# Token group 3 loaded whole and multiplied in plain fp32, with every block of work placed anew

## The edit

`PLAIN` becomes (0, 3): group 3 is loaded whole by SyncE's queue into the tile slot that group 0 used, once group 0's product is done, and is multiplied in plain fp32. `BY_DMA` shrinks from groups 3 to 7 to groups 4 to 7. All tables of places have new numbers; the seven filler matmuls (`WARM_AT`) move from place 1038 to 1027. A bank is now released by `h2_ready` and `xc_ready` together.

```diff
@@ -25,60 +25,61 @@
 GROUP_AT = dict(
...
-    turn=(209, 353, 433, 577, 705, 833, 1009, 1017),
...
-    hidden=(241, 371, 497, 625, 755, 865, 1014, 1020),
...
-    gates=(-1, 385, -1, 642, -1, 897, -1, 1023),
...
-    cast=(-1, -1, -1, 1, 3, 7, 14, 20),
...
-    add1=(-1, -1, -1, 6, 11, 18, 24, 35),
...
+    turn=(113, 289, 482, 545, 689, 849, 1010, 1017),
...
+    hidden=(161, 369, 497, 625, 721, 881, 1014, 1020),
...
+    gates=(-1, 385, -1, 642, -1, 945, -1, 1023),
...
+    cast=(-1, -1, -1, -1, 2, 4, 6, 19),
...
+    add1=(-1, -1, -1, -1, 9, 13, 24, 28),
 )
...
 ITEM_AT = dict(
...
-    conv=(449, 450, 593, 721, 723, 817, 1011, 1015, 1021, 1026, 1028, 1033),
-    mix=(451, 465, 594, 722, 724, 818, 1012, 1016, 1024, 1027, 1030, 1035),
...
-    keep=(29, 31, 40, 53, 55, 65, 81, 92, 96, 98, 100, 104),
...
-    turn=(609, 641, 753, 898, 1010, 1018, 1025, 1029, 1032, 1036, 1039, 1042),
...
-    product=(643, 754, 945, 1013, 1019, 1022, 1031, 1034, 1037, 1040, 1041, 1043),
...
+    conv=(465, 466, 562, 690, 753, 851, 1011, 1015, 1022, 1025, 1029, 1036),
+    mix=(481, 498, 563, 691, 785, 853, 1012, 1016, 1024, 1028, 1030, 1038),
...
+    keep=(28, 31, 38, 51, 58, 63, 76, 87, 90, 93, 97, 101),
...
+    turn=(561, 641, 833, 850, 1009, 1018, 1021, 1031, 1033, 1037, 1039, 1042),
...
+    product=(657, 817, 852, 1013, 1019, 1026, 1032, 1034, 1035, 1040, 1041, 1043),
...
-TXT_AT = dict(turn=337, hidden=354, gates=369, stats=4, uv=12, norm=10, move=13, relu=16, sigmoid=18, rstd=2)
+TXT_AT = dict(turn=241, hidden=273, gates=305, stats=3, uv=12, norm=9, move=11, relu=13, sigmoid=17, rstd=1)
...
-WARM_AT = {1038: 7}
+WARM_AT = {1027: 7}
...
-PLAIN = 1
-BY_DMA = 3
+PLAIN = (0, 3)
+CHIP = (1, 2)
+FIRST_AFTER = 2
@@ -267,7 +268,10 @@
...
-        x_loaded = [[sem(f"x_loaded{g}_{n}") for n in range(len(LOADS[g]) - 1)] for g in range(BY_DMA)]
+        WHOLE = sorted(PLAIN + CHIP)
+        SPLIT = [g for g in range(GROUPS) if g not in PLAIN]
+        BY_DMA = [g for g in SPLIT if g not in CHIP]
+        x_loaded = {g: [sem(f"x_loaded{g}_{n}") for n in range(len(LOADS[g]) - 1)] for g in WHOLE}
...
@@ -354,15 +358,28 @@
...
+        def x_slot(g):
+            return WHOLE.index(g) % X_SLOTS
+
+        def ring(g):
+            return SPLIT.index(g) % RING
+
+        def wait_ring(eng, g):
+
+            if SPLIT.index(g) >= RING:
+                eng.wait_ge(tok_done, SPLIT[SPLIT.index(g) - RING] + 1)
+
         def load_x(eng, g, n):
             k = slice(LOADS[g][n], LOADS[g][n + 1])
+            if WHOLE.index(g) >= X_SLOTS:
+                eng.wait_ge(tok_done, WHOLE[WHOLE.index(g) - X_SLOTS] + 1)
             src = x[g - 1, :, k, :] if g else x0[k, :, :].rearrange("k p t -> p k t")
-            eng.dma_start(x_sb[:, g % X_SLOTS, k, :], src).then_inc(x_loaded[g][n], 16)
...
@@ -380,6 +397,9 @@
...
+            for g in WHOLE[X_SLOTS:]:
+                load_x(sp, g, 0)
+                load_x(sp, g, 1)
...
@@ -432,18 +452,17 @@
...
             def load_high(g):
-                if g == BY_DMA:
-                    pool.wait_ge(x_loaded[BY_DMA - 1][0], 16)
-                if g >= PLAIN + RING:
-                    pool.wait_ge(tok_done, g - RING + 1)
+                if g == BY_DMA[0]:
+                    pool.wait_ge(x_loaded[FIRST_AFTER][0], 16)
+                wait_ring(pool, g)
                 for n, k in enumerate(HALF_KC):
-                    nc.gpsimd.dma_start(x_high[:, g % RING, k, :], x[g - 1, :, k, :]).then_inc(high_loaded[g % RING][n],
...
@@ -894,37 +916,39 @@
...
             def tok(g, kc):
-                if g < PLAIN and kc in LOADS[g]:
+                if g in PLAIN and kc in LOADS[g]:
                     pe.wait_ge(x_loaded[g][LOADS[g].index(kc)], 16)
                 if g == 0:
                     pe.wait_ge(w_tok_ready, kc + 1)
                 if g >= 4 and kc == 0:
 
                     b, half = divmod(g - 4, HALVES)
-                    pe.wait_ge(h2_ready, ITEMS_PER_B * b + (half + 1 if half < HALVES - 1 else half + 2))
-                if g < PLAIN:
+                    read = ITEMS_PER_B * b + (half + 1 if half < HALVES - 1 else half + 2)
+                    pe.wait_ge(h2_ready, read)
+                    pe.wait_ge(xc_ready, read)
+                if g in PLAIN:
                     for t in range(2):
-                        last = nc.tensor.matmul(h_of(g)[:, t, :], x_sb[:, g % X_SLOTS, kc, t * P:(t + 1) * P], w_tok[:, kc, :],
+                        last = nc.tensor.matmul(h_of(g)[:, t, :], x_sb[:, x_slot(g), kc, t * P:(t + 1) * P], w_tok[:, kc, :],
                                                 start=(kc == 0 and t == 0), stop=(kc == KC - 1),
                                                 skip_group_check=True)
...
@@ -1089,6 +1113,7 @@
...
                 if place in WARM_AT:
                     pe.wait_ge(xnT_ready, GROUPS)
+                    pe.wait_ge(gate_ready, B)
                     keep_warm(xt_ps[:, 0:P], WARM_AT[place])
```

More of the change, by code:

```diff
@@ L27 @@
 GROUP_AT = dict(
-    stats=(2, 6, 13, 23, 31, 40, 50, 57),
-    rstd=(0, 4, 8, 15, 21, 32, 41, 44),
-    norm=(4, 12, 21, 34, 46, 58, 71, 76),
-    turn=(209, 353, 433, 577, 705, 833, 1009, 1017),
-    move=(6, 15, 27, 36, 49, 61, 73, 79),
-    hidden=(241, 371, 497, 625, 755, 865, 1014, 1020),
-    relu=(9, 19, 37, 42, 60, 66, 78, 83),
-    sums=(10, 15, 27, 32, 44, 49, 60, 64),
-    gates=(-1, 385, -1, 642, -1, 897, -1, 1023),
-    sigmoid=(-1, 22, -1, 44, -1, 68, -1, 85),
-    gated=(-1, 10, -1, 22, -1, 40, -1, 52),
@@ L39 @@
[L39 to L47, removed]
-    cast=(-1, -1, -1, 1, 3, 7, 14, 20),
-    negate0=(-1, -1, -1, 11, 20, 26, 43, 50),
-    add0=(-1, -1, -1, 5, 9, 13, 23, 30),
-    negate1=(-1, -1, -1, 14, 23, 35, 45, 56),
-    add1=(-1, -1, -1, 6, 11, 18, 24, 35),
+    stats=(0, 8, 15, 21, 31, 39, 49, 57),
@@ new lines @@
+    rstd=(0, 3, 7, 11, 21, 27, 34, 44),
+    norm=(2, 12, 22, 30, 44, 55, 67, 75),
+    turn=(113, 289, 482, 545, 689, 849, 1010, 1017),
+    move=(5, 15, 26, 35, 46, 61, 72, 78),
+    hidden=(161, 369, 497, 625, 721, 881, 1014, 1020),
+    relu=(7, 19, 36, 41, 56, 65, 77, 81),
+    sums=(7, 16, 22, 32, 38, 52, 59, 63),
+    gates=(-1, 385, -1, 642, -1, 945, -1, 1023),
+    sigmoid=(-1, 21, -1, 43, -1, 68, -1, 83),
+    gated=(-1, 8, -1, 23, -1, 39, -1, 48),
+    high=(23, 24, 45, 52, 69, 70, 85, 86),
@@ new lines @@
+    low=(18, 19, 34, 40, 55, 56, 67, 68),
+    mid=(8, 16, 29, 37, 48, 66, 73, 82),
+    tap0=(6, 13, 26, 30, 41, 51),
+    tap2=(11, 14, 27, 33, 46, 54),
+    chip_high0=(-1, 1, 6, -1, -1, -1, -1, -1),
+    chip_high1=(-1, 4, 10, -1, -1, -1, -1, -1),
+    chip_low0=(-1, 2, 5, -1, -1, -1, -1, -1),
+    chip_low1=(-1, 4, 10, -1, -1, -1, -1, -1),
+    cast=(-1, -1, -1, -1, 2, 4, 6, 19),
+    negate0=(-1, -1, -1, -1, 14, 20, 34, 50),
+    add0=(-1, -1, -1, -1, 5, 10, 16, 26),
+    negate1=(-1, -1, -1, -1, 18, 25, 42, 53),
@@ L53 @@
+    add1=(-1, -1, -1, -1, 9, 13, 24, 28),
 )
 ITEM_AT = dict(
-    put=(-1, -1, 33, -1, -1, 57, -1, -1, 82, -1, -1, 94),
-    conv=(449, 450, 593, 721, 723, 817, 1011, 1015, 1021, 1026, 1028, 1033),
-    mix=(451, 465, 594, 722, 724, 818, 1012, 1016, 1024, 1027, 1030, 1035),
-    stats=(20, 21, 29, 38, 39, 45, 58, 63, 65, 69, 73, 77),
-    rstd=(12, 25, 29, 31, 36, 37, 48, 51, 56, 58, 64, 70),
-    centre=(28, 30, 39, 52, 54, 62, 77, 86, 90, 91, 97, 101),
-    keep=(29, 31, 40, 53, 55, 65, 81, 92, 96, 98, 100, 104),
@@ L63 @@
-    scale=(24, 25, 34, 42, 43, 48, 61, 66, 70, 72, 75, 79),
-    round=(16, 17, 27, 34, 39, 46, 49, 54, 61, 62, 66, 68),
-    lscale=(19, 26, 38, 43, 45, 53, 57, 59, 60, 63, 69, 71),
-    turn=(609, 641, 753, 898, 1010, 1018, 1025, 1029, 1032, 1036, 1039, 1042),
-    ints=(41, 51, 64, 70, 74, 80, 87, 93, 95, 99, 102, 103),
-    product=(643, 754, 945, 1013, 1019, 1022, 1031, 1034, 1037, 1040, 1041, 1043),
-    out=(33, 41, 53, 59, 62, 68, 74, 76, 78, 80, 81, 82),
-    fin=(28, 33, 42, 47, 50, 55, 65, 67),
-)
@@ L73 @@
-TXT_AT = dict(turn=337, hidden=354, gates=369, stats=4, uv=12, norm=10, move=13, relu=16, sigmoid=18, rstd=2)
-RHS_AT = dict(turn=370, low=0, round=11, out=14, fold=22, fold_low=55, high=0, fold_high=63)
+    put=(-1, -1, 33, -1, -1, 60, -1, -1, 79, -1, -1, 92),
+    conv=(465, 466, 562, 690, 753, 851, 1011, 1015, 1022, 1025, 1029, 1036),
+    mix=(481, 498, 563, 691, 785, 853, 1012, 1016, 1024, 1028, 1030, 1038),
+    stats=(20, 23, 29, 36, 42, 47, 58, 62, 65, 70, 72, 77),
+    rstd=(12, 15, 18, 32, 33, 35, 45, 50, 55, 58, 64, 67),
@@ new lines @@
+    centre=(27, 32, 39, 49, 57, 64, 74, 84, 89, 94, 96, 99),
+    keep=(28, 31, 38, 51, 58, 63, 76, 87, 90, 93, 97, 101),
+    scale=(24, 28, 35, 43, 48, 50, 61, 66, 71, 74, 75, 79),
+    round=(14, 17, 25, 30, 37, 40, 47, 51, 56, 60, 61, 65),
+    lscale=(20, 22, 36, 38, 42, 43, 49, 53, 57, 63, 66, 68),
+    turn=(561, 641, 833, 850, 1009, 1018, 1021, 1031, 1033, 1037, 1039, 1042),
+    ints=(40, 47, 59, 62, 71, 80, 88, 91, 95, 98, 100, 102),
```

(75 more changed lines are left out.)

## The program it belongs to

```python
h = einsum('bhid,oi,od->bho', x, weighted_sum, weight)     # token layer: x is (4, 512, 256, 4)
h = concatenate([h, txt], axis=1)                          # (4, 589, 256)
a = layernorm(h)
gate = sigmoid(relu(a @ gate_w1 + gate_b1) @ gate_w2 + gate_b2)
glob = gate * (a @ U_w) * cumsum(a @ V_w, axis=1)
h = h + conv3(a, conv_w) + glob @ out_w + out_b            # conv3: three taps along the sequence, per channel
q, s = int8_rows(layernorm(h))                             # absmax of each row / 127
qr, sr = int8_cols(rhs)
return h + (q @ qr) * s * sr
```

## Where the time went without the edit

| what | value |
|---|---|
| times of the runs | 97.6, 99.67, 99.58 us; median 99.58 us |
| profiled execution | time 97.6 us, span 97.5 us |
| PE, DVE, ACT, POOL busy | 89.4, 79.8, 75.5, 60.6 us |
| PE's granted clock | full speed in all 40 slices |
| queue q0 (x_high, x_low) | 10.49 MB, 47.5% of 16 DMA engines' span |
| queue q1 (x_sb and others) | 6.47 MB, 21.4% |
| x_low<-x_dram, issue to landing | x10, 512 KB, 7.8 us |
| x_sb<-x_dram, issue to landing | x4, 512 KB, 9.2 us |
| L541, ScalarE negates half a group | x10, 1062 ns |

### One profiled run, no edit

One profiled execution on the slowest core, in us unless ns is written; L12 is line 12 of the kernel. 1 busy time (PEld: TensorE's weight loads), 2 busy tenths in 40 slices (PEclk: granted clock), 3 DMA queues, 4 the chain that ended last, 5 costly groups with the idle time before them and its releaser, 6 DMA issues.

```text
span 97.5 us, 2095 instructions
## 1 busy us (share of the span) xinstructions
PE 89.4 (92%) x682; PEld 82.5 (85%) x682; DVE 79.8 (82%) x217; ACT 75.5 (77%) x151; POOL 60.6 (62%) x105
## 2 busy tenths in 40 slices
PE   5999979999999999299999999999999799999960
PEld 5988789999859998299999999999999469879940
DVE  4282997799599999992989599999999999899680
ACT  1407966999898979984899999786689999898520
POOL 3000035985273747964279999981866896999930
PEclk9999999999999999999999999999999999999999
DMA  2999996599899999999979899982000033010374
GB/s 51 292 311 347 275 244 256 135 319 303 171 200 192 193 240 232 208 235 326 227 188 303 165 215 240 236 159 57 8 30 3 3 108 114 0 36 0 108 231 157
DMA packets 8137, 17.35 MB, mean 178 GB/s; under 512 B 855, under 2 KB 4799, under 8 KB 8127
## 3 DMA queue, kind: packets, MB, share of 16 engines
q0 software_dynamic: 2880, 10.49, 47.5%
q1 hardware_dynamic: 4815, 6.47, 21.4%
q10 hardware_dynamic: 432, 0.27, 1.3%
HBM read 14.81 MB, written 2.41 MB: 177 GB/s over the span
## 4 chain that ended last, share of the span: by engine, by line
PE 57%; DVE 19%; DMA 9%; issue 5%; POOL 4%; ACT 2%; POOLq 0%; DVEq 0%; ACTq 0%
DMA x_low<-x_dram 9%; PE h_ps L923 8%; PE h_ps L927 7%; PE h_ps L925 7%; PE h_ps L907 7%; DVE convT L798 5%; PE h_ps L1018 5%; DVE stats L717 4%; PE uvg_ps L989 3%; PE h_ps L1014 3%; PE acc_ps L1074 2%; PE xt_ps L973 2%; PE uvg_ps L1067 2%; PE xt_ps L1074 2%; DVE amax L828 2%
## 5 line engine op out<-in xcount | busy, mean ns | idle before, releaser
L923 PE MATMUL h_ps<-w_high,x_high 128*128 128x256 f32 x112 | 33.7, 301 | 2.4 <-DMA x_low<-x_dram 1.8
L927 PE MATMUL h_ps<-w_high,x_low 128*128 128x256 f32 x112 | 31.3, 279 | 0.0
L925 PE MATMUL h_ps<-w_low,x_high 128*128 128x256 f32 x112 | 31.3, 279 | 0.0
L409 POOL TENSOR_TENSOR rstd<-mv,exponent 128x2 f32<-128x2 f32 (+2 forms) x21 | 18.6, 916 | 16.0 <-DVE mv L720 16.0
L923 PEld LDWEIGHTS h_ps<-w_high,x_high 128*128 128x128 f32 x112 | 21.1, 188 | 3.3 <-ACT x_sb L653 2.1
L925 PEld LDWEIGHTS h_ps<-w_low,x_high 128*128 128x128 f32 x112 | 21.1, 188 | 0.2
L927 PEld LDWEIGHTS h_ps<-w_high,x_low 128*128 128x128 f32 x112 | 21.1, 188 | 0.0
L717 DVE BATCH_NORM_STATS2 stats<-h_ps 128x6 f32<-128x256 f32 (+1 forms) x36 | 13.8, 419 | 3.6 <-PE h_ps L1027 2.9
L798 DVE SCALAR_TENSOR_TENSOR convT<-xnT,conv_minus,convT 128x255 f32<-128x255 f32 (+1 forms) x24 | 13.3, 605 | 0.1
L445 POOL DMA_DIRECT2D x_low<-x_dram x10 | 9.1, 935 | 5.4 <-ACT x_low L541 5.4
L541 ACT ACTIVATE x_low<-x_high 128x1024 fp32r<-128x1024 f32 x10 | 10.6, 1062 | 0.7 <-DMA x_high<-x_dram 0.6
(11 more groups left out here) (121 smaller groups left out, 189.6 us busy)
## 6 DMA issues: line engine op xcount, KB each, us to landing
x_high<-x_dram POOLq DMA_DIRECT2D x10, 512.0 KB, 5.6
x_low<-x_dram POOLq DMA_DIRECT2D x10, 512.0 KB, 7.8
x_sb<-x_dram SPq DMA_DIRECT2D x4, 512.0 KB, 9.2
out_dram<-fin SPq DMA_DIRECT2D x8, 256.0 KB
x_sb<-x_dram SPq DMA_DIRECT2D x3, 256.0 KB, 4.2
par_sb<-par_dram SPq DMA_DIRECT2D x1, 325.0 KB, 8.8
txt_sb<-txt_dram SPq DMA_DIRECT2D x1, 308.0 KB
out_dram<-fin SPq DMA_DIRECT2D x4, 77.0 KB
```

Of the source, the lines that this page charges most:

```text
L409: nc.gpsimd.tensor_tensor(out_ap, var_ap, exponent[0:out_ap.shape[0], 0:out_ap.shape[1]], ALU.pow).then_inc(done, 1)
L923: nc.tensor.matmul(h_of(g)[:, t, :], x_high[:, g % RING, kc, at], w_high[:, kc, :], start=(kc == 0 and t == 0), stop=False, skip_group_che ...
L925: nc.tensor.matmul(h_of(g)[:, t, :], x_high[:, g % RING, kc, at], w_low[:, kc, :], start=False, stop=False, skip_group_check=True)
L927: last = nc.tensor.matmul(h_of(g)[:, t, :], x_low[:, g % RING, kc, at], w_high[:, kc, :], start=False, stop=(kc == KC - 1), skip_group_che ...
```

## Forecast, written ahead of the run

TensorE was taken to bound the kernel: 97.5 + 1.5 - 1.2 - 0.6 - 0.3 = 96.9 us, put a little higher at 97.3 us because two of three timed executions lay 2 us above the profiled one; range 95.3 to 99.9 us.

## Timing with the edit

Slower: a run takes 13.1% more time than it did.

The change made the kernel 13% slower: 110.66 us, the median of four executions (110.35 to 111.03), against 98.92 us for the kernel before (four executions, 97.6 to 99.67); the ratio is 1.131, 95% interval 1.124 to 1.138.

What follows compares the result with a forecast made beforehand.

Steps and rivals of the forecast that it cites:

- a group in fp32: Group 3 on TensorE: plain fp32 takes 7.13 us, a split group 5.63 us, so the change adds 1.5 us.
- a wait that goes: TensorE before group 4: the 1.76 us wait for its accumulating transfer vanishes, of which 1.2 us count as won.
- moved fillers: Seven filler matmuls, 1.56 us on the chain that ended last, move to where TensorE waits for scan and gate: 0.6 us won.
- earlier places: Start of the kernel: groups 0 and 1 and the text, placed earlier, fill short waits before 18 us, 0.3 us at most.
- the trade of group 3: Group 3 whole and in fp32: 1.5 us more on TensorE against 1.2 us won from group 4's wait.
- That TensorE bounds: From 48 to 56 us and 64 to 72.5 us TensorE is busy throughout at full clock, so it bounds the kernel.
- The transfers' relief: DMA queues: four of q0's twenty transfers go, 9.3 us less DMA time; 1.05 MB joins q1, 3.4 us more.
- The strongest way to slower: The 1.5 us stay, group 4's bank wait replaces the transfer's in full, fillers stay in the chain: 100.9 us; slower by over 2%, chance 0.14.

## Looking back

### Why the prediction was wrong

The prediction gave 97.3 us, from 95.3 to 99.9 us, as a sum of four terms for the span: plus 1.5 us for a group in fp32, minus 1.2 us of a wait that goes, minus 0.6 us for moved fillers, minus 0.3 us for earlier places. The kernel took 110.66 us. The cause is the new order of the blocks: with group 3 loaded whole and multiplied in fp32 but every block in its old order, the kernel took 98.48 us, 1.0006 times the kernel before (0.9961 to 1.0051).

**The step that failed: the earlier places of groups 0 and 1 and of the text would fill short waits before 18 us and win 0.3 us.** It read an earlier place as earlier work. A place on TensorE only gives the order; the block waits there until its input is ready. The transposes of group 0 moved from place 209, inside group 1, to place 113, in front of it, right behind the product whose result they need by way of VectorE, GpSimd and ScalarE. Putting only the new head of the order (the first blocks of every engine) into the old one cost 6.3 us of span (96.3 to 102.6 us) and 6.1 us of time (98.48 to 104.60 us). The traces of the two kernels divide it:

- TensorE waits 4.49 us for the normalized group.
- Behind the wait the clock is low. The four transposes take 0.77 us to the next start, not 0.41 us, and from 18.58 to 20.50 us nine matmuls start 0.21 us apart, not 0.12 us: together 1.2 us.
- Group 0's product ended at 12.97 us, not at 12.41 us, 0.6 us; why was not tested.

The first of these could be read ahead of the run, in the trace of the kernel before:

```profile
12.49 0.75 DVE L717 BATCH_NORM_STATS2 stats<-h_ps 128x6 f32<-128x256 f32 x2
...
15.59 1.02 ACT L636 ACTIVATE xn<-h_ps,coef 128x256 f32<-128x256 f32 x2 [0.91 <-POOL coef L414]
...
16.96 0.60 PE L973 MATMUL xt_ps<-ident,xn 128*128 128x128 f32 x4
```

TensorE ends group 0's product at 12.09 us. From the statistics on VectorE to the end of the normalization on ScalarE it is 4.1 us, and the input of the transposes is there at 16.61 us. TensorE fills that time with three quarters of group 1 (36 of its 48 matmuls) and reaches them at 16.96 us. Right behind the product it would have stood 16.61 - 12.09 = 4.5 us.

**The wait was one of three.** Each of the next three kernels ran once. Moving back TensorE's transposes alone made the kernel slower still, 116.16 us: TensorE then waited 4.57 us for group 1's own `x_low`, and ScalarE, 4.00 us for the transposes that now came later, so that the text, whose transposes had moved from place 337 to 241, was normalized 3.5 us later and TensorE waited 3.60 us for it. Moving back the split of group 1 ahead of group 0's statistics on VectorE and ScalarE alone gave 110.53 us, no gain. Both together brought group 1's start from 18.67 to 12.72 us but the time only to 109.65 us, since TensorE then waited 3.6 us for the text in front of group 2, a wait that its late start had hidden. With all of the head in its old order (four executions) group 2 started 8.1 us earlier and the time fell by 4.05 us, to 106.61 us. Of what was given back a part is seen: TensorE waited 1.09 us for a normalized group, and 0.54 and 0.59 us for ScalarE, which had stood 2.00 us for a cast transfer with a negation placed ahead of a copy that TensorE needs.

**A second step that failed: the fillers would move to where TensorE rather waits, 0.6 us won; the rest of the late order did not stand in the sum.** The fillers are 1.56 us of the chain that ended last in the kernel after as they were before, and the end stretch, from the end of the last token step to the end of the span, got 3.6 us longer. The chain of the kernel after:

```profile
82.74 0.50 ACT xnT L619
...
87.44 1.15 PE uvg_ps L1013 x4
...
93.03 1.56 PE xt_ps L1098 x14
```

The end stretch is 25.0 us in each of the four traces with the old late order (one of them the kernel before) and 28.6 or 28.7 us in each of the six with the new one, whatever the head does. TensorE's work in it is nearly the same, 20.6 us busy before and 20.9 us after; its idle time grows from 4.3 to 7.7 us. So 3.6 us belong to the late order. How they divide within it was not isolated. The chain of the kernel after passes through ScalarE there, which takes the copies of `glob` for groups 4 and 5 ahead of group 6's `xnT`, and stands 1.95 us for GpSimd first:

```profile
77.82 0.47 ACT L633 ACTIVATE gate<-xt_ps,par_sb 64x256 f32<-64x256 f32 x1 [0.59 <-PE xt_ps L1021]
80.25 1.87 ACT L642 ACTIVATE glob<-glob 32x256 fp32r<-32x256 f32 x4 [1.95 <-POOL glob L445]
82.14 0.60 ACT L651 ACTIVATE qT<-qt_ps 128x512 bf16<-128x512 int16 x1
82.63 0.59 ACT L619 ACTIVATE xnT<-xt_ps 128x512 f32<-128x512 f32 x1
```

The gates that feed it had moved from place 897 to 945, three token steps later.

**The middle.** The remaining 3.0 us of the span lie ahead of the end of the last token step; 0.6 us of them are there when group 3 starts (36.74 us in the kernel after, 36.14 us with only the head new). Behind that a part is seen: TensorE waits 0.99 us for GpSimd's `v` ahead of a transposition. The rest was not separated. A kernel with only the middle new took 103.44 us, but it joins the old order of GpSimd to the new one of the other engines, and what that joint costs was not measured. Nor do the shares add up in one way only: taken out of the new order the head gives 4.4 us of span, put into the old one it costs 6.3 us.

**Even, as forecast in kind: the trade of group 3.** The prediction counted 1.5 us for fp32 against 1.2 us of a wait that goes. In the run with the old order the wait of 1.76 us for group 4's accumulating transfer was gone, and from group 3's start to group 4's it took 9.81 us, not 11.05 us. So net of the wait fp32 cost 0.5 us there, not 1.5 us, and the wait went whole. In the traces this wins 1.2 us of span (96.3 against 97.5 us), while the medians are the same within half a per cent: the trace of the kernel before is of one of its longer executions, as its recorded spans lie between 95.7 and 97.9 us. That TensorE bounds held in this order too: it was busy for 90.5 of 96.3 us. In the new order it was busy for 94.5 of 109.2 us, and what it stood for came from the other engines. The transfers' relief in the kernel after was as worked out in direction: q0 fell by 8.1 us of packet time (9.3 us expected), q1 rose by 2.2 us (3.4 us expected).

**A span set beside a time.** The sum gave 96.9 us of span, and the forecast of 97.3 us of time lies 0.4 us above it. In every execution that is on record with both, the time is 1.7 to 1.9 us longer than the span (111.03 and 109.2 us in the kernel after). So a span of 96.9 us stands for about 98.7 us of time, still 12 us short.

**The strongest way to slower was the wrong one.** It named group 4's bank and the fillers, 100.9 us. The bank cost TensorE no wait at group 4 in the kernel after. Each stretch was sized by durations, and no block of the new tables was held against the time at which its input is ready.

**The clock.** The trace of the kernel after shows 0.79 of the full clock from 15 to 20 us and 0.87 from 20 to 25 us, behind 4.49 us in which TensorE stood; the old order keeps 1.00 in the same stretches. At the lower of the two levels, 1.2 GHz, matmuls of 256 columns start 0.21 us apart, at 2.4 GHz 0.12 us. By the Trainium skill, "TensorE: Matmul & The Clock Gate", Part 1, the throttled state is the default and activity releases it; behind the wait this trace agrees, as TensorE is busy for 9.88 us from 20 to 30 us and the clock is back at 1.00 from 25 to 30 us.

### What to carry to other kernels

When a change lays blocks anew on engines that run in order, take for each block moved earlier the time at which its input was ready in the old trace, and compare it with the time at which its engine would now reach it; here that is one subtraction, 4.5 us, and 4.49 us were measured. Look at the other engines' queues as well: a wait can have two gates that open at the same time, and a third hidden behind them, and an engine that gets its input later passes that on to every block behind it in its queue, so that undoing one part of a bad order can make it worse. And time the arithmetic change in the old order first: it takes one run to see that an even trade and a bad schedule came together.

### What the runs showed that was not expected

- An earlier start can go with a slower kernel. With only TensorE's first transposes and hidden layer put back, group 1 began 0.7 us earlier (17.96 against 18.67 us) and the kernel took 5.5 us more (one execution): the transposes came 5.9 us later, and ScalarE, and behind it the text, with them.
- The end stretch was the same to 0.1 us, 25.0 or 28.6 to 28.7 us, in ten traces whose last token step ended anywhere from 71.29 to 85.71 us: in these kernels it goes with the late order, and what is lost ahead of it comes on top.
- Less DMA traffic together with a dearer product did not move the time: 2.1 MB less on q0, 1.05 MB more on q1 and group 3 in fp32, in the old order, gave a ratio of 1.0006.
